# Layer 1 of a graph layer with experts: the gathered groups of a chunk at four fixed tiles

## The chip, the cores and the metric

The kernel runs on one core of a Trainium2 chip as one launch. The metric is the time of the whole launch on the device in microseconds (us), as the median of several executions. The core has five engines with an instruction queue each: PE (TensorE), DVE (VectorE), ACT (ScalarE), POOL (GpSimd) and SP (SyncE, which only issues transfers and waits). Each works through its queue in order; semaphores tie them together.

## The reference, cut to what matters

A graph network of two layers on 6250 nodes with 256 features and 206,250 edges sorted by destination, and after it a layer of eight experts of which each row uses two. The change lies in the sums over edges of the first graph layer:

```python
def _gcn_layer(x, W, b, src, dst, norm, n_nodes):
    xt = x @ W
    msg = xt[src] * norm[:, None]
    agg = jax.ops.segment_sum(msg, dst, num_segments=n_nodes)
    return jax.nn.relu(agg + b)
deg_out = jax.ops.segment_sum(edge_weight, src, num_segments=N_NODES)
deg_in = jax.ops.segment_sum(edge_weight, dst, num_segments=N_NODES)
norm = edge_weight * jax.lax.rsqrt(deg_out[src] * deg_in[dst] + EPS)
h6 = _gcn_layer(h5_all, W6, b6, src, dst, norm, N_NODES)
h7 = _gcn_layer(h6, W7, b7, src, dst, norm, N_NODES)
out = h7 @ Wp + bp
```

## The kernel before, in words

The edges are cut into tiles of 128. Layer 1 sums them in two ways at the same time, inside one loop that is written out in full.

The first 720 tiles are made dense. Thirty tiles (`CT`) are a chunk, and there are 24 chunks. For each tile DVE makes one-hot matrices (`tile_one_hots`, L1092 to L1094), ACT makes two further weighted parts from them (`tile_parts`, L1460), PE multiplies them into a bank (`build_tile`, L1714, three products), and DVE adds the bank into the chunk's adjacency buffer `adj` (`add_tile`, L1112). DVE loads the places of ten adds into registers ahead of every tenth tile (`tile_offsets`, L1099). PE builds two tiles ahead: at tile t it waits for the add of tile t and builds tile t + 2. The buffer has two halves. While a chunk is built in one half, PE applies the chunk before it, which is in the other, in 26 steps of one or two products with the features (`apply_step`, L1722). The steps lie at tiles 3 to 28 of the chunk under construction, so that tiles 29, 0, 1 and 2 have no apply step. SP stores each finished chunk to HBM for layer 2 (`store_chunk`, L617, 3307.5 KB). ACT clears an applied half in four slices (`zero_chunk`, L1452) at tiles 12, 20, 27 and 29. The first slice waits until the chunk's store has landed, and the first add of the next chunk waits for the last slice.

The remaining edges are summed in groups of eight tiles. POOL gathers the rows of a group by eight indirect DMAs (`gathers`, L805) into a ring of four groups; a slot comes free when PE has summed its group. DVE makes a group's matrices (`next_matrix`, L1122 to L1128), PE multiplies (`sums`, L1736, 16 matmuls), ACT copies the result (`copy_sums`, L1443), PE merges it with what the group before has left over (`combine`, L1746 and L1748), ACT copies that (`copy_rows`, L1449), and SP stores it (`store_group`, L602). `copy_rows` and `store_group` of a group both wait until the store of the group before has landed.

In the loop 96 groups lie beside the 720 tiles. `GROUP_AT` puts eight of them on every 60 tiles, one every seven tiles from tile 2, and `COMBINE_AFTER` puts the combine three tiles behind the sums. In a chunk with an even number (first kind) the sums therefore stand at its tiles 2, 9, 16 and 23, in one with an odd number (second kind) at tiles 0, 7, 14 and 21. ACT has its `copy_sums` one tile later than PE has the sums, and DVE makes the matrix of the next group at the tile of the sums. The order at one tile is, on PE: build, apply step, sums, combine; on ACT: parts of the tile three ahead, `copy_sums`, `copy_rows`, zero slice.

Behind the loop 16 more groups and the end of the last chunk's apply follow (the tail), then layer 2, which reads the stored chunks back, and the experts.

Of the kernel before, what the change touches and what calls it, by code (L numbers as in the profile page):

```python
# [21 lines left out]
GPI = 8  # L22
# [10 lines left out]
CT = 30  # L33
# [1 line left out]
TW = 7  # L35
LOOP_GROUPS = 96
STEP_FROM = 3
GROUP_AT = [7 * s + 2 for s in range(GPI)]
COMBINE_AFTER = 3
EARLY_PAIRS, LOOP_PAIRS, TAIL_FROM = 9, 22, 4  # L40
MERGED_PAIRS = 10, 11
PAIR_SLOTS = 4
# [34 lines left out]
def gnn_moe_kernel(nc, A):  # L77
# [32 lines left out]
    with ExitStack() as ctx:  # L110
# [361 lines left out]
        def flag(eng):  # L472
            eng.wait_ge(setup_done, SETUP_DONE)
            return eng.value_load(bad_i[0:1, 0:1], min_val=0, max_val=1)

        def chunk_slot(it, u):

            return 2 * it - 1 + u // CT, u % CT - STEP_FROM
# [75 lines left out]
        def _(sp):  # L554
# [106 lines left out]
            with sp.If(bad < 1):  # L661
# [6 lines left out]
                for it in range(LOOP_GROUPS // GPI):  # L668
                    for u in range(2 * CT):
                        c, step = chunk_slot(it, u)  # L670
                        if u - COMBINE_AFTER in GROUP_AT:
                            n = it * GPI + GROUP_AT.index(u - COMBINE_AFTER)
                            store_group(0, n)
                        if step == 0 and c >= 0:
                            store_chunk(c)
                        if step == STEPS and c >= 0:
                            store_rows(0, c)
# [178 lines left out]
        def _(dve):  # L856
# [499 lines left out]
            with dve.If(bad < 1):  # L1356
                dve.wait_ge(scalars_made, 1)
                dve.memset(cm[:, :, GROWS + 1:], 0.0)
                next_matrix(0, 0)
                for t in range(OH_RING):  # L1360
                    tile_one_hots(t)
                for it in range(LOOP_GROUPS // GPI):
                    for u in range(2 * CT):
                        t = it * 2 * CT + u
                        if t % LOADED == 0:
                            offs = tile_offsets(t)
                        add_tile(t, offs[t % LOADED])
                        if t + OH_RING < DT:
                            tile_one_hots(t + OH_RING)
                        if u in GROUP_AT:  # L1370
                            n = it * GPI + GROUP_AT.index(u) + 1
                            next_matrix(0, n)

                def merge_rows(L):
                    dve.wait_ge(applied[L], SLICES * CHUNKS)
# [7 lines left out]
                for k in range(TAIL):  # L1383
                    if k == TAIL_FROM:
                        merge_rows(0)
                    n = LOOP_GROUPS + k + 1
                    if n < L1_GROUPS:
                        next_matrix(0, n)
                    for b in TAIL_PAIRS[k]:
                        tail_pair(b)  # L1390
# [27 lines left out]
        def _(act):  # L1418
# [191 lines left out]
            with act.If(bad < 1):  # L1610
# [6 lines left out]
                for it in range(LOOP_GROUPS // GPI):  # L1617
                    for u in range(2 * CT):
                        c, step = chunk_slot(it, u)
                        if it * 2 * CT + u + OH_RING < DT:  # L1620
                            tile_parts(it * 2 * CT + u + OH_RING)
                        if u - 1 in GROUP_AT:
                            copy_sums(0, it * GPI + GROUP_AT.index(u - 1))
                        if u - COMBINE_AFTER in GROUP_AT:
                            n = it * GPI + GROUP_AT.index(u - COMBINE_AFTER)
                            copy_rows(0, n)
                        if c >= 0:
                            chunk_copies(c, step)
                for k in range(TAIL):
                    n = LOOP_GROUPS + k  # L1630
                    copy_sums(0, n)
# [48 lines left out]
        def _(pe):  # L1680
# [215 lines left out]
            with pe.If(bad < 1):  # L1896
                for t in range(2):
                    build_tile(t)
                for it in range(LOOP_GROUPS // GPI):
                    for u in range(2 * CT):  # L1900
# [4 lines left out]
                            build_tile(t + 2)  # L1905
                        if c >= 0 and 0 <= step < STEPS:
                            apply_step(0, c, step)
                        if u in GROUP_AT:
                            n = it * GPI + GROUP_AT.index(u)
                            sums(0, n)  # L1910
                        if u - COMBINE_AFTER in GROUP_AT:
                            n = it * GPI + GROUP_AT.index(u - COMBINE_AFTER)
                            combine(0, n)
                pe.wait_ge(added, DT)
                for k in range(TAIL):
                    n = LOOP_GROUPS + k
# [105 lines left out]
```

## Time and profile before

| | us |
|---|---|
| median of 3 runs (3756.7 to 3762.29) | 3757.43 |
| the profiled execution | 3768.03 |
| its span, first to last instruction | 3766.2 |
| PE busy (share of the span) | 2956.5 (79%) |
| DVE busy | 1993.1 (53%) |
| ACT busy | 1382.1 (37%) |
| POOL busy | 1988.1 (53%) |

The page cuts the span in 40 equal slices of 94 us and gives the busy share in tenths. The loop with the change fills about slices 6 to 18 of these, counted from one:

```profile
PE   4577289988999989996579888888988664588885
DVE  7999886777777777752102333333333354333332
ACT  5577355555555555542201111111111110354443
POOL 0000177665655665666277777777777672133332
PEclk9989699999999999998899998888988865799998
```

PEclk is the TensorE clock that was granted, in tenths of full speed. A busy PE is not a PE at its peak: matmuls are pipelined, and their ends are modelled. In the rows further down, a time in the first column counts from the start of the span, and what stands in brackets is the engine's idle time before the row and what ended it.

### The profile page before, as it was taken

The numbers are of one execution on the slowest core, as the hardware profiler recorded it, in microseconds if no ns is written. First come the engines' busy times: TensorE is split into PE (matmuls) and PEld (weight loads), VectorE is DVE, ScalarE is ACT, GpSimd is POOL, SyncE is SP. The second block draws the span as 40 slices with busy tenths as digits, with TensorE's granted clock in tenths as the row PEclk, the third lists the DMA queues.
The fourth block names the chain that finished last, engine by engine and source line by source line (L and its number), as shares of the span: only waits on it lengthen the run. The fifth ranks groups of instructions, "written<-read, shape, count | busy, mean of one in ns | idle before, by whom it ended". The sixth has DMA issues, their size and how long they took to land.

```text
span 3766.2 us, 58587 instructions
## 1 busy us (share of the span) xinstructions
PE 2956.5 (79%) x17257; PEld 2013.8 (53%) x17257; DVE 1993.1 (53%) x7494; ACT 1382.1 (37%) x3705; POOL 1988.1 (53%) x2006
## 2 busy tenths in 40 slices
PE   4577289988999989996579888888988664588885
PEld 3456145555555555564356655555655422477774
DVE  7999886777777777752102333333333354333332
ACT  5577355555555555542201111111111110354443
POOL 0000177665655665666277777777777672133332
PEclk9989699999999999998899998888988865799998
DMA  3001355555544555557466666666666642233334
GB/s 102 0 18 36 91 170 161 163 164 163 162 140 150 161 165 161 165 176 235 121 184 197 200 200 202 202 201 202 193 199 198 213 126 71 56 60 57 58 59 104
DMA packets 208606, 535.63 MB, mean 142 GB/s; under 512 B 42924, under 2 KB 138436, under 8 KB 202052
## 3 DMA queue, kind: packets, MB, share of 16 engines
q0 software_dynamic: 105936, 263.26, 28.2%
q1 hardware_dynamic: 99796, 253.82, 19.4%
q10 hardware_dynamic: 2592, 15.16, 1.0%
q8 instruction: 131, 2.15, 0.2%
q14 instruction: 151, 1.24, 0.1%
HBM read 380.42 MB, written 158.05 MB: 143 GB/s over the span
## 4 chain that ended last, share of the span: by engine, by line
PE 38%; DVE 19%; DMA 17%; issue 9%; ACT 7%; POOL 6%; DVEq 2%; SPq 1%; ACTq 0%; POOLq 0%
PE bank L1722 15%; DMA acc<-arena 8%; PE bank L1714 6%; POOL arena L805 6%; DMA zrow<-zsum 5%; DVE arena L942 3%; ACT arena L1452 3%; PE bank L1746 3%; PE bank L1748 3%; PE bank L1736 2%; ACT arena L1460 2%; PE bank L1768 2%; PE bank L1863 2%; DMA zsum<-zc 2%; PE bank L1873 1%
## 5 line engine op out<-in xcount | busy, mean ns | idle before, releaser
L805 POOL DMA_INDIRECT arena<-table,src_i x1792 | 1719.2, 959 | 843.6 <-issue 514.0
L1722 PE MATMUL bank<-arena 128*128 128x257 f32 x4704 | 1215.0, 394 | 5.5 <-ACT zcd L1469 5.5
L1722 PEld LDWEIGHTS bank<-arena 128*128 128x128 f32 x4704 | 876.2, 196 | 227.0 <-issue 103.1
L1460 ACT ACTIVATE arena<-arena 128x128 bf16<-128x128 bf16 x1440 | 482.5, 393 | 295.4 <-DVE arena L1094 292.9
L1714 PE MATMUL bank<-arena 128*128 128x343 bf16 x2160 | 440.5, 313 | 187.0 <-ACT arena L1460 145.0
L1112 DVE TENSOR_TENSOR arena<-arena,bank 128x343 f32 x720 | 365.7, 508 | 345.0 <-PE bank L1714 264.0
L1714 PEld LDWEIGHTS bank<-arena 128*128 128x128 bf16 x2160 | 180.5, 97 | 426.9 <-issue 197.8
L852 POOL DMA_INDIRECT acc<-arena x105 | 168.0, 1600 | 346.3 <-ACT arena L1567 230.4
L1736 PE MATMUL bank<-arena,s_all 128*32 128x257 f32 x3584 | 264.0, 416 | 67.7 <-DMA arena<-table,src_i 52.8
L1686 PE MATMUL bank<-arena 128*128 128x150 bf16 x1616 | 188.0, 275 | 111.1 <-DVE arena L942 108.8
L1863 PE MATMUL bank<-arena 128*128 128x128 f32 x1680 | 224.3, 289 | 61.5 <-DVE arena L1277 61.3
L1443 ACT COPY zs<-bank 128x257 f32<-128x257 f32 x224 | 83.1, 371 | 504.7 <-PE bank L1736 490.6
L1122 DVE TENSOR_TENSOR arena<-iota_f,rel 128x256 bf16<-128x256 f32 x224 | 94.1, 420 | 296.2 <-PE bank L1748 270.1
L1863 PEld LDWEIGHTS bank<-arena 128*128 128x128 f32 x1680 | 207.3, 201 | 78.6 <-DVE arena L1277 78.3
L1449 ACT COPY zc<-bank 64x257 f32<-64x257 f32 x224 | 82.3, 368 | 441.3 <-PE bank L1748 414.5
L796 POOL PARTITION_ALL_REDUCE bad_all<-bad_f x1 | 0.4, 380 | 440.6 <-DVE bad_f L1084 440.6
L1094 DVE TENSOR_SCALAR arena<-iota_b,arena 128x128 bf16<-128x128 bf16 x720 | 231.3, 321 | 0.0
L1686 PEld LDWEIGHTS bank<-arena 128*128 128x128 bf16 x1616 | 143.0, 116 | 157.8 <-DVE arena L942 153.8
L1092 DVE TENSOR_SCALAR arena<-iota_key,arena 128x343 bf16<-128x343 bf16 x720 | 226.0, 314 | 0.0
L1873 PE MATMUL bank<-arena 128*128 128x256 f32 x840 | 202.2, 384 | 0.0
L1736 PEld LDWEIGHTS bank<-arena,s_all 128*32 128x32 f32 x3584 | 98.8, 115 | 187.7 <-issue 94.0
L1093 DVE TENSOR_SCALAR arena<-iota_b,arena 128x128 bf16<-128x128 bf16 x720 | 189.7, 263 | 0.0
(216 smaller groups left out, 3420.4 us busy)
## 6 DMA issues: line engine op xcount, KB each, us to landing
chunks<-arena SPq DMA_DIRECT2D x24, 3307.5 KB
arena<-chunks SPq DMA_DIRECT2D x22, 3307.5 KB, 13.2
arena<-table,src_i POOLq DMA_INDIRECT x1792
zsum<-zc SPq DMA_DIRECT2D x224, 64.2 KB
arena<-sorted_x SPq DMA_DIRECT2D x105, 132.5 KB, 2.1
zrow<-zsum SPq DMA_DIRECT2D x50, 257.0 KB, 4.5
arena<-in_W ACTq DMA_DIRECT2D x16, 512.0 KB, 14.1
arena<-chunks ACTq DMA_DIRECT2D x2, 3307.5 KB, 19.0
```

What stands on the lines that cost most here:

```text
L805: pool.indirect_dma_start(gat[:, r, j, :], None, table[L], bass.IndirectOffsetOnAxis(ap=src_i[:, col:col + 1], axis=0)).then_inc(gathered[ ...
L1092: dve.tensor_scalar(ohk[:, r], iota_key[:, 0:KEYS], key[:, t:t + 1], None, ALU.is_equal)
L1093: dve.tensor_scalar(ohl[:, r], iota_b[:, :], lo_f[:, t:t + 1], None, ALU.is_equal)
L1094: dve.tensor_scalar(parts[:, r, 0], iota_b[:, :], lo_f[:, t:t + 1], w3f[:, 0, t:t + 1], ALU.is_equal, ALU.mult).then_inc(onehot_made, 1)
L1112: dve.tensor_tensor(win, win, ps_b[t % 2].rearrange("p (h w) -> p h w", w=TW), ALU.add).then_inc(added, 1)
L1460: last = act.activation(parts[:, r, i], ohl[:, r], ACT.Copy, scale=w3f[:, i, t:t + 1])
L1686: last = pe.matmul(ps_do, oh_lo[:, r, j // TI, :, j % TI], whi[:, r, j // TI, :, :, j % TI].rearrange("p i n -> p (i n)"), start=False, st ...
L1714: last = pe.matmul(ps_b[t % 2], parts[:, t % OH_RING, i], ohk[:, t % OH_RING], start=(i == 0), stop=(i == 2))
L1722: last = pe.matmul(ps_ap, adj[:, c % 2, h, 0:P], xp[:, h], start=(h == 0), stop=(h == XB_ALL - 1))
L1736: last = pe.matmul(ps_seg[q * WIN:(q + 1) * WIN, :], s_mat[:, r, q * TQ + j], gat[:, r, q * TQ + j], start=(j == 0), stop=(j == TQ - 1))
L1863: last = pe.matmul(ps_h[j % 2][:, c], w1_e[:, j % 2, k, c * P:(c + 1) * P], xeT[:, j % 2, k], start=(k == 0), stop=(k == KD - 1))
L1873: last = pe.matmul(ps_y[j % 2], hs[:, j % 2, c], w2_e[:, j % 2, c], start=(c == 0), stop=(c == HC - 1))
```

## The change

The four groups of every chunk stand at the same tiles, whatever the chunk's number: sums at tiles 0, 1, 13 and 16 of the chunk, their combines at tiles 1, 2, 15 and 18. At one tile PE and ACT now do the combine side of one group before the sums side of the next, and ACT does both behind its zero slice. `copy_sums` stands at the tile of the sums on ACT. DVE makes the matrices at tiles 6, 9, 20 and 24, each for the group two further on, and makes two ahead of the loop instead of one; in the tail the first turn has none left to make. SP's stores move with the combines.

```diff
-GROUP_AT = [7 * s + 2 for s in range(GPI)]
-COMBINE_AFTER = 3
+SUMS_AT, COMBINE_AT, MATRIX_AT = (0, 1, 13, 16), (1, 2, 15, 18), (6, 9, 20, 24)
...
+        def groups_at(places, t):
+
+            c, u = divmod(t, CT)
+            return [4 * c + places.index(u)] if u in places else []
+
# SP
-                        if u - COMBINE_AFTER in GROUP_AT:
-                            n = it * GPI + GROUP_AT.index(u - COMBINE_AFTER)
+                        for n in groups_at(COMBINE_AT, it * 2 * CT + u):
                             store_group(0, n)
# DVE
                 next_matrix(0, 0)
+                next_matrix(0, 1)
...
-                        if u in GROUP_AT:
-                            n = it * GPI + GROUP_AT.index(u) + 1
-                            next_matrix(0, n)
+                        for n in groups_at(MATRIX_AT, t):
+                            next_matrix(0, n + 2)
...
-                    if n < L1_GROUPS:
+                    if k and n < L1_GROUPS:
                         next_matrix(0, n)
# ACT
-                        if u - 1 in GROUP_AT:
-                            copy_sums(0, it * GPI + GROUP_AT.index(u - 1))
-                        if u - COMBINE_AFTER in GROUP_AT:
-                            n = it * GPI + GROUP_AT.index(u - COMBINE_AFTER)
-                            copy_rows(0, n)
                         if c >= 0:
                             chunk_copies(c, step)
+                        for n in groups_at(COMBINE_AT, it * 2 * CT + u):
+                            copy_rows(0, n)
+                        for n in groups_at(SUMS_AT, it * 2 * CT + u):
+                            copy_sums(0, n)
# PE
-                        if u in GROUP_AT:
-                            n = it * GPI + GROUP_AT.index(u)
+                        for n in groups_at(COMBINE_AT, t):
+                            combine(0, n)
+                        for n in groups_at(SUMS_AT, t):
                             sums(0, n)
-                        if u - COMBINE_AFTER in GROUP_AT:
-                            n = it * GPI + GROUP_AT.index(u - COMBINE_AFTER)
-                            combine(0, n)
```

## Rows read from the trace of the kernel before

**Rows 1.** Windows of L1714 by chunk: window, length, PE and PEld busy, clock, DMA, GB/s.
```profile
467.63:508.49 40.86, 19.41 (x92) 6.88 (x91) 0.94 0.44 113
508.49:557.41 48.92, 18.09 (x91) 7.62 (x91) 1.00 0.58 180
557.41:609.65 52.24, 18.09 (x91) 7.39 (x91) 1.00 0.58 178
...
961.85:1015.37 53.52, 18.78 (x90) 7.51 (x91) 0.97 0.49 148
...
1527.46:1576.86 49.40, 18.10 (x91) 7.61 (x91) 1.00 0.53 165
1576.86:1630.10 53.24, 18.55 (x91) 7.44 (x91) 0.97 0.49 149
```

**Rows 2.** Timeline of PE, chunk 10 (first kind): start, length, what ran, idle before.
```profile
960.18 0.60 PE L1714 MATMUL bank<-arena 128*128 128x343 bf16 x3
961.85 0.61 PE L1714 MATMUL bank<-arena 128*128 128x343 bf16 x3 [1.06 <-DVE arena L1112]
...
976.69 0.60 PE L1714 MATMUL bank<-arena 128*128 128x343 bf16 x3
...
979.48 0.61 PE L1714 MATMUL bank<-arena 128*128 128x343 bf16 x3 [0.32 <-DVE arena L1112]
...
981.93 0.60 PE L1714 MATMUL bank<-arena 128*128 128x343 bf16 x3
...
984.48 0.61 PE L1714 MATMUL bank<-arena 128*128 128x343 bf16 x3
...
987.58 0.60 PE L1714 MATMUL bank<-arena 128*128 128x343 bf16 x3 [1.62 <-ACT arena L1460]
...
998.99 0.60 PE L1714 MATMUL bank<-arena 128*128 128x343 bf16 x3 [0.17 <-ACT arena L1460]
...
1001.46 0.60 PE L1714 MATMUL bank<-arena 128*128 128x343 bf16 x3 [1.01 <-ACT arena L1460]
```

**Rows 3.** Timeline of PE, chunk 11 (second kind).
```profile
1015.37 0.61 PE L1714 MATMUL bank<-arena 128*128 128x343 bf16 x3 [1.08 <-DVE arena L1112]
1015.91 1.08 PE L1736 MATMUL bank<-arena,s_all 128*32 128x257 f32 x16
...
1019.74 0.60 PE L1714 MATMUL bank<-arena 128*128 128x343 bf16 x3 [0.42 <-ACT arena L1460]
...
1022.38 0.61 PE L1714 MATMUL bank<-arena 128*128 128x343 bf16 x3
...
1023.70 0.60 PE L1714 MATMUL bank<-arena 128*128 128x343 bf16 x3
...
1026.31 0.60 PE L1714 MATMUL bank<-arena 128*128 128x343 bf16 x3
...
1028.72 0.61 PE L1714 MATMUL bank<-arena 128*128 128x343 bf16 x3
```

**Rows 4.** Timeline of ACT, chunks 10 and 11.
```profile
963.46 0.69 ACT L1460 ACTIVATE arena<-arena 128x128 bf16<-128x128 bf16 x2 [0.33 <-DVE arena L1094]
...
967.25 0.37 ACT L1443 COPY zs<-bank 128x257 f32<-128x257 f32 x1 [0.15 <-PE bank L1736]
...
984.85 1.99 ACT L1452 COPY arena<-zero 128x2160 f32<-128x2160 f32 x1
...
1035.89 1.98 ACT L1452 COPY arena<-zero 128x2160 f32<-128x2160 f32 x1
```

**Rows 5.** Timeline of SP, chunk 11: its store of the finished chunk.
```profile
1023.55 0.58 SPq L617 DMA_DIRECT2D chunks<-arena  x1
```

**Rows 6.** Tile view of zsum in the loop: the stores' time to landing.
```profile
DMA to landing us min/median/max: 2.2/2.9/3.7
```

**Rows 7.** Timeline of POOL, start of the loop: the sixteenth gather.
```profile
473.50 0.95 POOL L805 DMA_INDIRECT arena<-table,src_i  x1 [0.30 <-issue]
```

**Rows 8.** Timeline of PE, start of the loop: the build at tile 2.
```profile
470.26 0.60 PE L1714 MATMUL bank<-arena 128*128 128x343 bf16 x3 [0.47 <-DVE arena L1094]
```

## The prediction

> **What bounds the kernel now.** I read the page's slices first. In the loop PE is at nine tenths and more, DVE, ACT and POOL at five to eight tenths, so that what PE waits for in the loop is what can be won. Then I cut the loop into chunks, at the build of each chunk's tile 0 [rows 1]. Chunks 1 to 22 come in two lengths by turns. The eleven of the first kind (even numbers) run from 52.24 us in chunk 2 to 53.24 us in chunk 22, mean 52.92; the eleven of the second kind from 48.92 us in chunk 1 to 49.40 us in chunk 21, mean 49.04. The work is the same, only the places of the groups differ, so that a place is worth up to 3.9 us a chunk. Third, PE's timeline in one chunk of each kind, with what ended each idle time.
>
> A plain tile takes 1.31 us on PE (1022.38 to 1023.70) [rows 3]. Sums add 1.10 us to one (1026.31 to 1028.72 is 2.41), a combine adds 1.24 us (981.93 to 984.48 is 2.55) [rows 2]. Three waits recur in the first kind. At tile 9 the builds are 2.79 us apart (976.69 to 979.48), ended by DVE's add; the 1.10 us of sums there lie inside the wait for DVE's ten offsets. At tile 13 they are 3.10 us apart (984.48 to 987.58), 1.62 us of it idle on ACT: the combine at tile 12 holds ACT's copy back, and the zero slice of 1.99 us behind it [rows 4] stands ahead of the parts that PE needs. At tile 21 it is the same, 2.47 us (998.99 to 1001.46). At the chunk's end the builds are 1.67 us apart (960.18 to 961.85). From chunk 10 on, chunks of the first kind have a granted clock of 0.97 (a piece of the chunk at the level of 1.2 GHz) where the others have 1.00, and they are 53.5 us instead of 52.
>
> **The change part by part: a chunk of the new order.** Instructions and bytes stay the same; only places move. I lay a chunk out from the durations above, in us from the build of its tile 0.
>
> *Tiles 0 to 3.* Sums start 0.54 behind the build and last 1.08 [rows 3], so tile 1 begins at 1.55. Its combine needs ACT's copy of these sums, 0.37 long and 0.15 behind the sums [rows 4]: it starts at 2.1, not 2.05, and ends at 3.35. Before, three tiles lay between; now there is one build, and that covers all but this. With the second sums tile 2 begins at 4.45. Its build (0.54) and the same copy end at 5.0, the combine at 6.2. Tile 3 without a group takes 1.40 (1019.74 to 1022.38 is 2.64, less a combine), so tile 4 could begin at 7.6. Here the change adds a wait. ACT's copy of the second combine waits until the first group's store has landed: first combine 3.35, copy 3.75, store issued 3.9, landing 2.9 later [rows 6], copy done at 7.2. Queued behind it on ACT are the parts of two activations, 0.69 [rows 4], which PE needs for tile 4: 7.9, and with the hand-over tile 4 begins at 8.0. With a landing of 2.2 it begins at 7.6, with 3.7 at 8.8. I take 8.0, by the median.
>
> The Trainium skill, "DMA: Bandwidth & Descriptors", section "Anatomy of one DMA — SWDGE (gpsimd) path", gives a small transfer a fixed 2.0 us plus its bytes at 436 GB/s, by which I estimate 2.15 us for this store of 64.2 KB. By it tile 4 would begin at 7.6, and the kernel would be some 9 us faster than I say; the measured 2.9 is on another queue than the page's fit, and I stay with it.
>
> *Tiles 4 to 12.* Five plain tiles to 14.55. At tile 9 the wait for the offsets stays at 2.79, since DVE still has a matrix just ahead of it, but no sums use it now. That costs 1.10 against the first kind. Tiles 10 and 11 take 2.45 (979.48 to 981.93): tile 12 begins at 19.8, tile 13 at 21.1.
>
> SP has the chunk's store behind both group stores: the second copy ends at 7.2, its store follows, the chunk's store is issued at about 7.9. In chunk 11 it was issued at 1023.55 [rows 5], 8.2 behind tile 0, and ACT's first zero slice began 12.34 later, at 1035.89 [rows 4]; so it lands within 12.3. Here it lands by 20.2, where the slice could start at 19.9. Slice (2.0) and parts (0.69) end at 22.95. Tile 13 has sums and lasts until 23.5, so nothing waits: the 1.62 us of tile 13 go, and 0.5 us of cover is left.
>
> *Tiles 13 to 29.* 13 with sums to 23.5, 14 plain to 24.8, 15 with a combine to 27.35, 16 with sums to 29.8, 17 plain, 18 with a combine to 33.65, 19 plain to 34.95. The zero slice of tile 20 can start when the apply of tile 19 is done. Nothing but tiles 20 and 21 covers it: parts 0.69, slice 1.99, parts 0.69 put tile 22 at 38.35, a wait like that of the first kind. The slice of tile 27 has no group near it. Seven plain tiles end at 47.5, tile 29 (1.67) at 49.2. The granted clock should be 1.00, as in the second kind, which also begins with sums at tile 0. DVE's matrices lie beside PE at new places; at tiles 6, 20 and 24 a plain tile follows. POOL needs 8 × 1.25 us (0.95 and 0.30 between [rows 7]) for each group's gathers and has a chunk's length for each slot, as before.
>
> *The start.* The second group's sums now stand at tile 1 of chunk 0. Its last gather, the sixteenth, starts at 473.50 [rows 7]. With 0.95 and a landing of 2.2 to 3.7 (nearest row: the stores) the sums can start at 476.4 (475.7 to 477.2) and tile 2 at 477.5, where it was built at 470.26 [rows 8]. Nothing hides these 7.2, and the sums that leave tiles 2 and 9 give back little, as those stand in waits. I take a loss of 6.5 (5 to 8) in chunk 0. The matrix made ahead of the loop stands beside ACT's first zero slices and costs nothing; uncovered, it would be 1 us. The tail keeps its shape: its gathers are released by its own sums, which move with the end of the loop.
>
> *The sum.* First kind 52.92 to 49.2, eleven times: −41. Second kind 49.04 to 49.2, twelve times with chunk 23: +2. Start: +6.5. Together −33 us. Against the profiled execution's own 3768.0 that is 3735; the median of the runs shown is 3757.4, 10.6 us shorter, and I take the same difference from it: 3724.
>
> **The rivals.**
>
> *More is won (−70 us, 3687).* PE's work at tiles 0 to 2 gives DVE and ACT time, and the waits at tiles 9 and 21 shrink towards those of the second kind, by 1.6 a chunk: 23 × 1.6 = 37 more. For it: the second kind has hardly a wait at 21. Against it: there sums stand at 21.
>
> *The places don't matter much (about 3754, no change).* Waits only move: the store's landing at 3.7 (+0.8 at tile 4) and half a microsecond more at tiles 9 and 13 take back 1.3 × 23 = 30. A variant comes from the Trainium skill, "TensorE: Matmul & The Clock Gate", section "HAM oscillation": idle gaps send the clock down and each is paid for again. If the idle at tiles 9 and 21 did this in each chunk, it would cost what chunks 10 and 2 differ by, 1.3 × 23 = 30, the same end; against it, chunk 2 has both gaps with a clock of 1.00.
>
> *Slower: the chunk's store lands behind the zero slice (3786).* ACT then holds the slice, all parts behind it and so PE's builds. The point from which it costs is a landing of 12.8 after the issue. From 14.2 on, all that I expect to win is gone; at 15.5 it is 2.7 × 23 = 62 lost, which gives 3786. For it: POOL gathers two groups without a pause from tile 0 on, beside this store. Against it: in the second kind too gathers run beside it, and it lands within 12.3.
>
> **How the numbers follow.** Forecast 0.50: 3724, with its own range 3706 to 3742 (about 0.8 us a chunk either way, the span of tile 4). More won 0.22, no change 0.14, slower 0.14. The range that leaves out no more than 2 in 10 goes from 3690, into the first rival, to 3764, past the second. A measurement of this kernel can tell about 0.2% (7.5 us) from no change. Faster takes the forecast, the first rival and a little of the second's near side: 0.74; same 0.12; slower 0.14.
>
> **What would show it.** Right: every chunk from 1 to 22 lasts about 49.2 and the lengths by turns are gone; the clock is 1.00 in each; the wait at tile 13 is gone; tile 4 waits 0.4 on ACT; the wait at tile 9 stays and stands open; chunk 0 is 6.5 longer. Wrong: chunks of 47.6 or 50.5 and more, a first zero slice released by the chunk's store, or a loop that is shorter while the tail takes it back.

## The result: slower by 1.6%

| | before | after |
|---|---|---|
| median beside each other, 8 runs each, us | 3757.78 | 3818.16 |
| lowest and highest, us | 3751.53, 3768.15 | 3808.59, 3833.61 |
| the profiled execution, us | 3768.03 | 3816.0 |
| its span, us | 3766.2 | 3814.2 |

The ratio is 1.0163, with a 95% interval of 1.0141 to 1.0184. The forecast was 3724 with a range to 3764, and faster at 0.74: it was wrong in sign.

The page's busy times are the first thing to see. DVE, ACT and POOL have moved by 6 us or less, so the work is the same. PE's busy time grew by 23.8 us (2956.5 to 2980.3), which is about half of the 48.0 by which the span grew: half was lost in waiting, and half in the same products taking longer.

```profile
span 3814.2 us, 58587 instructions
PE 2980.3 (78%) x17257; PEld 2041.2 (54%) x17257; DVE 1987.9 (52%) x7494; ACT 1382.6 (36%) x3705; POOL 1986.4 (52%) x2006
```

The windows by chunk show where (after, build of each tile 0, now L1716; columns as in [rows 1]): chunks 0, 1, 2, 3, 10, 21 and 22.

```profile
468.46:519.84 51.38, 21.96 (x91) 7.19 (x91) 0.77 0.44 111
519.84:575.80 55.96, 20.29 (x90) 8.17 (x91) 0.88 0.56 170
575.80:630.14 54.34, 18.99 (x90) 8.10 (x91) 0.94 0.50 152
630.14:681.82 51.68, 18.80 (x90) 8.07 (x91) 0.97 0.50 156
...
1001.93:1056.05 54.12, 19.46 (x91) 8.23 (x91) 0.94 0.47 149
...
1585.47:1637.17 51.70, 18.80 (x91) 7.98 (x91) 0.97 0.49 155
1637.17:1691.43 54.26, 19.11 (x91) 8.16 (x91) 0.94 0.47 149
```

Chunks 0 to 22 took 1162.5 us before (467.63 to 1630.10 in [rows 1]) and take 1223.0 after: 60.5 more, which is the whole difference of the medians (60.4). The two profiled executions differ by less, 48.0, because that of before lies 10.3 over its median and that of after 2.2 under; what comes behind tile 0 of chunk 23 took 2136.1 in the one and 2122.8 in the other. That rest lies between 2107 and 2144 in the traces of all the kernels below that do the whole work, so that a single execution's time says less of the loop than its windows do. The 60.5 have three parts. Chunk 0 is 10.5 longer (51.38 against 40.86), chunk 1 is 7.0 longer (55.96 against 48.92), and chunks 2 to 22 have a mean of 53.12 where it was 51.08: 2.04 × 21 = 43. Every chunk was to last 49.2, and none does. Lengths by turns are still there, and the granted clock, which was to be 1.00, is 0.94 and 0.97.

Chunk 10 on PE (after, timeline: start, length, what ran, idle before) is to be held against [rows 2]. Tile 9 begins with the build at 1016.07, tiles 10 to 13 with those at 1022.22, 1024.77, 1026.49 and 1028.42:

```profile
1016.07 0.60 PE L1716 MATMUL bank<-arena 128*128 128x343 bf16 x3
1016.51 1.03 PE L1724 MATMUL bank<-arena 128*128 128x257 f32 x4
1022.22 1.04 PE L1716 MATMUL bank<-arena 128*128 128x343 bf16 x3 [4.68 <-DVE arena L1115]
1023.05 1.92 PE L1724 MATMUL bank<-arena 128*128 128x257 f32 x4
1024.77 1.07 PE L1716 MATMUL bank<-arena 128*128 128x343 bf16 x3
...
1026.49 1.07 PE L1716 MATMUL bank<-arena 128*128 128x343 bf16 x3
...
1028.42 0.60 PE L1716 MATMUL bank<-arena 128*128 128x343 bf16 x3
```

Two losses lie in it. From the build at tile 9 to the next it is 6.15 us, with PE idle for 4.68 on DVE's add; before it was 2.79. And behind that idle time the same four apply products take 1.92 instead of 1.03 and a build 1.04 to 1.07 instead of 0.60: PE runs at the 1.2 GHz level until 1028.42. DVE's own timeline of that stretch shows why the add is late, if one reads the hole in it:

```profile
1015.98 0.41 DVE L1131 TENSOR_TENSOR s_all<-arena,w_sb 128x256 f32<-128x256 bf16 x1
1021.65 0.51 DVE L1115 TENSOR_TENSOR arena<-arena,bank 128x343 f32 x1 [5.26 <-issue]
```

DVE has finished its matrix, has nothing to wait for ("issue") and does nothing that counts as busy for 5.26 us. What runs in the hole is the load of the ten offsets, which the page doesn't list as DVE's work; the view of its line has it as DVEq. Its length in the whole launch (count, ns min/median/max, first to last start), before and then after:

```profile
L1099 DVEq TENSOR_LOAD <-off_i x72: 1061/2300/3984, 454.0 to 1658.9; - x72
```
```profile
L1102 DVEq TENSOR_LOAD <-off_i x72: 1061/2296/5853, 455.8 to 1725.2; - x72
```

The same 72 loads, most at the same two lengths, and a maximum that grew. One by one: before, in chunk 10 and in chunk 11, and after, in chunk 10 and in chunk 11.

```profile
L1099 DVEq TENSOR_LOAD <-off_i x1: 2295/2295/2295, 976.4 to 976.4; - x1
L1099 DVEq TENSOR_LOAD <-off_i x1: 3722/3722/3722, 1027.3 to 1027.3; - x1
```
```profile
L1102 DVEq TENSOR_LOAD <-off_i x1: 5550/5550/5550, 1015.9 to 1015.9; - x1
L1102 DVEq TENSOR_LOAD <-off_i x1: 4337/4337/4337, 1070.4 to 1070.4; - x1
```

To read these four one needs the chunk's store on SP: first before, chunk 10 (chunk 11 is [rows 5], issued at 1023.55), and then after, chunk 10, with the store's median time to landing in after, from the view of its transfers.

```profile
961.97 0.42 SPq L617 DMA_DIRECT2D chunks<-arena  x1
```
```profile
1009.49 0.58 SPq L621 DMA_DIRECT2D chunks<-arena  x1
chunks<-arena SPq DMA_DIRECT2D x24, 3307.5 KB, 11.9
```

In the first kind of before the store was issued right at tile 0 and had landed by about 974; the load at 976.4 came after it and took 2.30. In the second kind the load at 1027.3 fell into the store's flight and took 3.72, at a tile where it takes 1.06 without a store. After the change the store stands behind two group stores, flies from about +8 to +20 in every chunk, and the load at +14 falls into it in every chunk. That is an agreement in time, in two kernels. Whether the store is the cause, the experiments tell.

### The profile page after: what moved, and what is told of

The parts are those of the page before. It is cut to its first block, busy times and chain, and to the rows that moved or that the text cites. A ratio compares the mean times of both kernels' runs of the same rounds, so it can differ in the third digit from the quotient of the medians.

```text
span 3814.2 us, 58587 instructions
## 1 busy us (share of the span) xinstructions
PE 2980.3 (78%) x17257; PEld 2041.2 (54%) x17257; DVE 1987.9 (52%) x7494; ACT 1382.6 (36%) x3705; POOL 1986.4 (52%) x2006
## 3 DMA queue, kind: packets, MB, share of 16 engines
q1 hardware_dynamic: 99796, 253.82, 19.2%
q10 hardware_dynamic: 2592, 15.16, 1.0%
q8 instruction: 131, 2.15, 0.2%
## 4 chain that ended last, share of the span: by engine, by line
PE 27%; POOL 20%; issue 15%; DMA 15%; DVE 15%; ACT 5%; DVEq 2%; SPq 1%; POOLq 0%; ACTq 0%
POOL arena L808 18%; PE bank L1724 9%; DMA acc<-arena 7%; PE bank L1716 6%; DMA sorted_x<-arena 4%; DVE arena L945 3%; PE bank L1738 3%; DVE arena L1115 2%; PE bank L1865 2%; DMA zrow<-zsum 2%; ACT arena L1455 2%; PE bank L1748 2%; PE bank L1875 1%; PE bank L1750 1%; POOL sorted_x L816 1%
## 5 line engine op out<-in xcount | busy, mean ns | idle before, releaser
L1724 PE MATMUL bank<-arena 128*128 128x257 f32 x4704 | 1243.8, 401 | 5.5 <-ACT zcd L1472 5.5
L1724 PEld LDWEIGHTS bank<-arena 128*128 128x128 f32 x4704 | 896.0, 200 | 235.5 <-issue 104.5
L1716 PE MATMUL bank<-arena 128*128 128x343 bf16 x2160 | 462.9, 326 | 214.1 <-DVE arena L1115 119.8
L1716 PEld LDWEIGHTS bank<-arena 128*128 128x128 bf16 x2160 | 194.2, 101 | 445.8 <-DVE arena L1115 202.0
L1738 PE MATMUL bank<-arena,s_all 128*32 128x257 f32 x3584 | 273.1, 427 | 143.6 <-DMA arena<-table,src_i 128.7
L1865 PEld LDWEIGHTS bank<-arena 128*128 128x128 f32 x1680 | 205.0, 199 | 81.9 <-DVE arena L1280 81.7
L1688 PEld LDWEIGHTS bank<-arena 128*128 128x128 bf16 x1616 | 142.0, 116 | 156.7 <-DVE arena L945 152.8
## 6 DMA issues: line engine op xcount, KB each, us to landing
chunks<-arena SPq DMA_DIRECT2D x24, 3307.5 KB, 11.9
arena<-chunks SPq DMA_DIRECT2D x22, 3307.5 KB, 13.4
zsum<-zc SPq DMA_DIRECT2D x224, 64.2 KB
arena<-chunks ACTq DMA_DIRECT2D x2, 3307.5 KB, 19.8
```

Source lines behind the costliest of these rows:

```text
L1688: last = pe.matmul(ps_do, oh_lo[:, r, j // TI, :, j % TI], whi[:, r, j // TI, :, :, j % TI].rearrange("p i n -> p (i n)"), start=False, st ...
L1716: last = pe.matmul(ps_b[t % 2], parts[:, t % OH_RING, i], ohk[:, t % OH_RING], start=(i == 0), stop=(i == 2))
L1724: last = pe.matmul(ps_ap, adj[:, c % 2, h, 0:P], xp[:, h], start=(h == 0), stop=(h == XB_ALL - 1))
L1738: last = pe.matmul(ps_seg[q * WIN:(q + 1) * WIN, :], s_mat[:, r, q * TQ + j], gat[:, r, q * TQ + j], start=(j == 0), stop=(j == TQ - 1))
L1865: last = pe.matmul(ps_h[j % 2][:, c], w1_e[:, j % 2, k, c * P:(c + 1) * P], xeT[:, j % 2, k], start=(k == 0), stop=(k == KD - 1))
```

## The experiments

Each experiment stands beside runs of the kernel before on the same chip. Before takes 3755.75 to 3775.16 from chip to chip, so ratios are to be compared and not times.

Theory A: the register load is stretched by the chunk's store while it is in flight, and the long gap on PE then costs a second time by the clock. Rival B: DVE is late by the matrix that now stands at tile 9. Rival C: POOL's gathers, which now begin two groups at once, take the load's way.

**The store first.** The chunk's store goes to SP's queue ahead of the group stores, at the chunk's tile 0, as the first kind had it.

```diff
+                        if u % CT == 0 and c >= 0:
+                            store_chunk(c)
                         for n in groups_at(COMBINE_AT, it * 2 * CT + u):
                             store_group(0, n)
-                        if step == 0 and c >= 0:
-                            store_chunk(c)
```

> The changed kernel with one edit: SP issues the finished chunk's store at tile 0, ahead of the group stores, not behind two of them. Theory (store): DVE's load of ten offsets at tile 10 is slow because the 3.3 MB store reads SBUF at the same time. Then the store is over by about +11 us, the load of tile 10 falls from 4.0 and 5.5 us to about 1.1 and 2.3 us, the wait at tile 9 from 5.45 to 2.8 us, the half clock at tiles 10 to 12 goes, a chunk goes from 53.1 to about 49.2 us, and the kernel to about 3732 us (3715 to 3750). Rival (gathers): the load is slow because POOL now gathers two groups without a pause; the gathers stay, so load, chunk and time stay: 3818 us. Rival (matrix): the load is slow because of the matrix made just ahead of it at tile 9; that stays too: 3818 us.

Measured: 3898.88 against 3775.16, ratio 1.0332 (1.0299 to 1.0365). The load did what A says, and the time did the opposite. The load at tile 10 fell to 1.06 and 2.30 in the chunks with a store, and the step of tile 9 to 2.24. But tile 3 now takes 8.03 us instead of 1.88, and a chunk 56. SP, ACT and PE of chunk 10 (timeline):

```profile
1024.66 0.42 SPq L621 DMA_DIRECT2D chunks<-arena  x1
1028.45 10.70 SPq L606 DMA_DIRECT2D zsum<-zc  x2
1038.14 0.37 ACT L1452 COPY zc<-bank 64x257 f32<-64x257 f32 x1 [8.23 <-DMA zsum<-zc]
1039.25 1.02 PE L1716 MATMUL bank<-arena 128*128 128x343 bf16 x3 [7.15 <-ACT arena L1463]
1040.06 1.92 PE L1724 MATMUL bank<-arena 128*128 128x257 f32 x4
```

The first group's store of 64.2 KB was issued at 1028.45, 3.8 behind the chunk's store, and ACT's `copy_rows` of the second group, which waits for its landing, ran at 1038.14: 9.7 us at most for what takes 2.5 in the same chunk of after (the landings of the group stores here and below are read from the updates of their semaphore in the trace). Over chunks 2 to 22 it is 8.1 to 9.6 here and 2.5 to 3.3 in after. The new places put that wait on the path, which the old ones, seven tiles apart, didn't. So a small store behind the big one lands late. B falls as the cause of the long load: the matrix stands just ahead of it as it did. C doesn't fall by this run, as the load now begins at 1047.1 and the last of the two groups' sixteen gathers at 1045.31.

**The matrix later.** A test of B by itself: the matrix of tile 9 goes to tile 11.

```diff
-SUMS_AT, COMBINE_AT, MATRIX_AT = (0, 1, 13, 16), (1, 2, 15, 18), (6, 9, 20, 24)
+SUMS_AT, COMBINE_AT, MATRIX_AT = (0, 1, 13, 16), (1, 2, 15, 18), (6, 11, 20, 24)
```

> The changed kernel with the matrix of tile 9 made at tile 11, behind the load of the offsets at tile 10 in place of ahead of it. Theory (store) and rival (gathers): the load still lasts 4.0 and 5.5 us; DVE comes to it up to 1 us earlier, and the matrix delays the adds behind it: 3795 to 3825 us. Rival (matrix): the load falls to 1.1 and 2.3 us, the kernel to about 3732 us.

Measured: 3776.0 against 3775.16, ratio 1.0017 (1.0000 to 1.0034). The load stays long, at 6.2 to 7.6 and 3.8 to 4.0 in the two kinds of chunk, so the matrix doesn't make it so. It does stand ahead of the load on DVE: without it DVE comes to the load 1.4 us earlier (4.9 behind the store's issue instead of 6.3, medians), tiles 9 to 12 take 9.47 instead of 11.07, and a chunk lasts 51.45 instead of 53.12. The time came out below the range that A gave: its "up to 1 us" for the order on DVE was too small.

**The old kernel with a late store.** If A holds, the first kind of before must become slow when only its store is moved into the load. In before, the chunk's store is issued at step 3 (tile 6) instead of step 0; in the second kind that changes nothing, as no group store lies between these tiles there.

```diff
-                        if step == 0 and c >= 0:
+                        if step == 3 and c >= 0:
                             store_chunk(c)
```

> The kernel before, with SP's store of the finished chunk moved from tile 3 to tile 6 of its order. In chunks of the second kind nothing changes (no group store lies between). In the first kind it now stands behind the group store of tile 5, so that it is issued at about +11 us in place of +0.1. Theory (store): the first kind's load at tile 10 goes from 2.3 to about 5.5 us, its chunks from 53 to 56 or 58 us, of which up to 2 us is the zero slice of tile 12 that waits for the later landing: 3795 to 3815 us. Rivals (gathers, matrix): the load stays at 2.3 us, only the zero slice's wait is paid: 3757 to 3780 us.

Measured: 3843.7 against 3775.16, ratio 1.0196 (1.0161 to 1.0232). The windows of chunks 10 and 11:

```profile
999.02:1059.26 60.24, 19.07 (x90) 7.86 (x91) 0.94 0.42 131
1059.26:1108.22 48.96, 18.10 (x90) 7.61 (x90) 1.00 0.55 167
```

The first kind goes from 53.5 [rows 1] to 60.2, with loads of 8.3 to 8.7 us instead of 2.30 and the clock at 0.94; the second kind is untouched. Tile 9 takes 8.94 there (mean) instead of 2.79, and ACT's zero slices wait for the later store for no more than 1.2 us in the whole loop, so it isn't they. It is A without any of the new places, and stronger than expected: the load of 2.30 grows by up to 6.4 us when it begins 2.5 us behind the store's issue, where it grows by 3.2 in chunk 10 of after, 6.4 us behind it.

**Fifteen offsets at a time.** The load is moved out of the store's way: fifteen offsets at tiles 0 and 15 of a chunk instead of ten at 0, 10 and 20.

```diff
+        OFFS = 15
...
-                    off_i[0:1, t:t + LOADED], [mybir.EngineType.DVE], min_val=0, max_val=P,
+                    off_i[0:1, t:t + OFFS], [mybir.EngineType.DVE], min_val=0, max_val=P,
...
-                        if t % LOADED == 0:
+                        if t % OFFS == 0:
                             offs = tile_offsets(t)
-                        add_tile(t, offs[t % LOADED])
+                        add_tile(t, offs[t % OFFS])
```

> The changed kernel with DVE's offsets loaded fifteen at a time, at tiles 0 and 15, in place of ten at tiles 0, 10 and 20. At tile 15 (about +25 us) the store has landed, while gathers of the third group run. Theory (store): no wait at tile 9, the load at tile 15 lasts 1 to 3.5 us, a chunk about 48 us (47.5 to 49), the kernel 3690 to 3730 us. Rival (gathers): the load at tile 15 is slow as well, 4 to 7 us: 3780 to 3818 us. Rival (matrix): as the store theory, since no matrix stands just ahead of tile 15.

Measured: 3723.46 against 3775.16, ratio 0.9869 (0.9843 to 0.9895). The line of the load, and the waits of ACT in the loop (engine, line, waited for: us in total, times, longest):

```profile
L1103 DVEq TENSOR_LOAD <-off_i x48: 1539/3387/3779, 455.2 to 1607.6; - x48
ACT arena L1456 <- DMA chunks<-arena: 30.6, 22, 2.5
ACT zc L1453 <- DMA zsum<-zc: 29.6, 23, 2.0
```

No load is stretched but one, by 0.4. Tile 9 takes 1.30, the clock of chunks 2 to 22 is 1.00 in most (0.97 in three), and they have a mean of 48.44. What stands open now is the wait that the prediction had 0.5 us of cover for: ACT's first zero slice waits for the chunk's store, and tile 13 takes 3.44 instead of 2.41.

**The store from ACT's queue.** The small stores wait in the first experiment: is that the order within SP's queue? The change with the chunk's store issued by ACT at tile 0.

```diff
# SP
-                        if step == 0 and c >= 0:
-                            store_chunk(c)
...
# ACT
+                        if u % CT == 0 and c >= 0:
+                            act.wait_ge(added, CT * (c + 1))
+                            act.dma_start(chunks[c * P:(c + 1) * P, :], adj[:, c % 2].rearrange("p h w -> p (h w)")
+                                          ).then_inc(chunk_stored, 16)
```

> The changed kernel with the finished chunk's store issued at tile 0 from ACT's queue, so that it is as early as in e1_store_first but not ahead of the group stores in SP's queue. Theory (order in one queue): in e1 the 64 KB group store lands only 9.6 us after its issue because it stands behind the 3.3 MB store in the same queue. Here it lands in 2 to 4 us, the load of offsets at tile 10 lasts 1.1 and 2.3 us, a chunk about 48.1 us (e1's 56.3 less 6.2 at tile 3 and 2.0 of half clock), the ratio to before about 0.985. Rival (bandwidth): the big store takes the DMA engines, from whichever queue it comes; the group store lands after 9 us again, a chunk about 56 us, ratio 1.033.

Measured: 3887.46 against 3755.75, ratio 1.0356 (1.0337 to 1.0375). The bytes went to another queue (page, part 3: packets, MB, share):

```profile
q1 hardware_dynamic: 96484, 175.92, 13.6%
q10 hardware_dynamic: 5904, 93.06, 6.4%
```

In after q10 had 15.16 MB and q1 253.82. And the wait is still there (ACT, one chunk):

```profile
1042.40 0.37 ACT L1450 COPY zc<-bank 64x257 f32<-64x257 f32 x1 [8.96 <-DMA zsum<-zc]
```

The theory of one queue's order falls. A big store holds back the landing of a small one that is issued behind it, from whichever of the two queues. In this run the small one lands 8.6 to 10.4 us after its issue, and 0.4 to 2.3 us after the big one has landed, in every chunk from 2 to 22. The Trainium skill, "DMA: Bandwidth & Descriptors", section "Queues, rings and completion order", says that a DMA's semaphore increment lands only after every earlier write of the same DMA engine, across its queues. The trace agrees with it: in none of these 21 chunks does the small store land ahead of the big one from the other queue. It shows landing times and not the order of the writes themselves.

**The old places with fifteen offsets.** How much of the gain of fifteen offsets belongs to the places, and how much to the load?

```diff
 # before
+        OFFS = 15
...
-                        add_tile(t, offs[t % LOADED])
+                        add_tile(t, offs[t % OFFS])
```

> The kernel before with DVE's offsets loaded fifteen at a time, at tiles 0 and 15, the same edit as in e4_offsets_15. It asks whether the new places are worth anything once no load of offsets meets the chunk's store. Theory (the places are worth about 2 us a chunk, as the sum of the prediction had it): the old places come to 50 to 51 us a chunk, ratio 0.990 to 1.003, clearly over e4's 0.987. Rival (all of e4's gain is the loads'): ratio as e4, 0.987 or less.

Measured: 3758.03 against 3755.75, ratio 1.0005 (0.9995 to 1.0015); chunks 2 to 22 have a mean of 51.25. In the old places the edit is worth nothing. So 51.25 − 48.44 = 2.8 us a chunk are the places' own, once no load meets the store.

**The start spread.** Fifteen offsets, and in chunks 0 and 1 the groups at places that POOL and PE can keep up with.

```diff
+START_AT = {(SUMS_AT, 0): (2, 9, 16, 23), (COMBINE_AT, 0): (5, 12, 19, 26), (MATRIX_AT, 0): (6, 13, 20, 27),
+            (SUMS_AT, 1): (0, 6, 13, 16), (COMBINE_AT, 1): (1, 8, 15, 18)}
...
             c, u = divmod(t, CT)
+            places = START_AT.get((places, c), places)
```

> e4_offsets_15 with other places for the groups of chunks 0 and 1 alone: sums of chunk 0 at tiles 2, 9, 16, 23 and of chunk 1 at tiles 0, 6, 13, 16. Theory (start): in chunks 0 and 1 the second group's sums at tile 1 wait for POOL's gathers, which come one group in 10 us; spread out, chunk 0 goes from 51.9 to about 41.5 us and chunk 1 from 50.5 to about 48.5 us, 12 us in all, ratio about 0.984. Rival: the gathers are late anyway and the wait moves on to chunk 2: no gain, 0.987.

Measured: 3699.82 against 3755.75, ratio 0.9852 (0.9835 to 0.9868). Chunk 0 falls to 45.9 (51.9 with fifteen offsets alone), chunk 1 to 49.7. Chunk 0 doesn't come back to the 40.9 of before, though its sums stand where before had them; its clock is 0.83 where it was 0.94 [rows 1]. What keeps it down there was not found.

**All three.** The last kernel, with the chunk's store issued by ACT at tile 0 as above.

```diff
 # fifteen offsets, the start spread
-                        if step == 0 and c >= 0:
-                            store_chunk(c)
 # and on ACT, at u % CT == 0: the store
```

> The new places with all three: the chunk's store from ACT's queue at tile 0, offsets fifteen at a time, the spread start. Neither load of offsets (tiles 0 and 15) meets the store then, and the first zero slice no longer waits for it: chunk about 47.5 us, ratio about 0.975 (0.970 to 0.982). If the store of e5 still holds the group stores back, 1.02 and more.

Measured: 3856.76 against 3755.75, ratio 1.0268 (1.0251 to 1.0285). Tile 3 takes 8.23, a chunk about 55.7. The store at tile 0 costs the same with the load out of its way, so that its price is the wait for the group store and the slow tiles behind it (tiles 4 and 5 take 2.53 and 2.01).

**A small store in the same place.** The deciding run for A: the change with everything where it is, and only the chunk's store cut to 3 of its 49 blocks (203 KB instead of 3307.5), together with the loads that read it back in layer 2. Layer 2 then leaves out most of what it should sum, so of this kernel only the loop is read.

```diff
-                sp.dma_start(chunks[c * P:(c + 1) * P, :], adj[:, c % 2].rearrange("p h w -> p (h w)")
+                sp.dma_start(chunks[c * P:(c + 1) * P, 0:3 * AWID], adj[:, c % 2, 0:3].rearrange("p h w -> p (h w)")
...
```

> The changed kernel with the chunk's store, and layer 2's loads of it, cut to 3 of 49 blocks (203 KB in place of 3307 KB), so that layer 2 sums something else; only the loop is read. Places, order and waits stay as in the changed kernel. Theory (store): the load of ten offsets at tile 10 lasts 1.1 and 2.3 us though it comes at the same place, some 14 us into the chunk, with the same matrix ahead of it and the same gathers; the builds at tile 9 are 2.2 to 2.8 us apart in place of 5.45, the half clock goes, a chunk is 48 to 49.2 us in place of 53.1. Rivals (gathers, matrix): 4.0 and 5.5 us, 53 us.

Measured: one execution alone, 3675.94. The load's line, and the windows of chunks 2 and 3:

```profile
L1102 DVEq TENSOR_LOAD <-off_i x72: 1061/1872/2316, 454.7 to 1605.7; - x72
...
568.01:616.27 48.26, 18.11 (x91) 7.70 (x91) 1.00 0.45 117
616.27:663.94 47.67, 18.09 (x90) 7.72 (x91) 1.00 0.41 105
```

The longest of 72 loads is 2.32, where it was 5.85. In chunks 2 to 22 tile 9 takes 2.33, tiles 10 to 12 take 3.76 instead of 5.62, the clock is 1.00, and the mean is 48.02. Matrix, gathers, group stores and places are those of the change: with the bytes of the store goes all that was lost in these chunks, and with it rival C, as in chunk 10 the load comes 14.1 us behind tile 0, with the gathers beside it until 21.2, and takes 2.30. Chunk 0 stays long, at 50.68. Theory A is shown by this run and by the late store in before, from both sides.

**Offsets 18 and 12.** Is the 3.60 us of tile 13 in the spread kernel the load at tile 15, which DVE reaches there? Eighteen offsets at tile 0 and twelve at tile 18.

```diff
-        OFFS = 15
+        OFFS = (0, 18), (18, 12)
...
-                        if t % OFFS == 0:
-                            offs = tile_offsets(t)
-                        add_tile(t, offs[t % OFFS])
+                        for first, n in OFFS:
+                            if t % CT == first:
+                                offs = tile_offsets(t, n)
+                        add_tile(t, offs[t % CT % OFFS[1][0]])
```

> e7_spread_start with eighteen offsets loaded at tile 0 and twelve at tile 18, in place of fifteen at tiles 0 and 15. At tile 15 DVE has nothing in hand, and the builds at tile 13 are 3.6 us apart where sums alone would make it 2.4. At tile 18 the combine of tile 15, the sums of 16 and the combine of 18 have given DVE some 3 us of lead. Theory: the wait of 1.2 us at tile 13 goes and at most 0.5 comes back at tile 16 to 18, a chunk about 47.8 us in place of 48.8, ratio 0.977 to 0.982. Rival: a load of eighteen at tile 0 costs more at the chunk's start than that, ratio 0.985 or more.

Measured: 3726.48 against 3767.99, ratio 0.9895 (0.9864 to 0.9925). It was not the load: tile 13 still takes 3.47, and tile 29 grew to 2.58 by the longer load ahead of tile 0. A miss. What is left is the zero slice behind the chunk's store, which the next run tries.

**The store between the two group stores.** The spread kernel with the chunk's store at tile 2, behind the first group's store and ahead of the second's. It should land before the zero slice wants it, and hold back only a group store for which nobody waits before tile 15.

```diff
                         c, step = chunk_slot(it, u)
+                        if step == -1 and c >= 0:
+                            store_chunk(c)
                         for n in groups_at(COMBINE_AT, it * 2 * CT + u):
                             store_group(0, n)
-                        if step == 0 and c >= 0:
-                            store_chunk(c)
```

> e7_spread_start with the chunk's store issued at tile 2 from SP, behind the first group store and ahead of the second. In e4 ACT's first zero slice waits for the chunk's store in 22 chunks, 30.6 us in all. Theory: the first group store is on its way 0.5 us before the big one and lands in 2 to 4 us, as in the second kind of the kernel before, where the two follow each other as well; the second lands late, but the next to wait for it is the copy at tile 15. The big store lands at about +16.5, ahead of the slice, no load of offsets meets it, a chunk about 47.3 us in place of 48.8, ratio about 0.977 (0.973 to 0.982). Rival: a group store issued that close ahead is held back by the big one too, as in e1 and e5: ACT waits some 8 us for it, a chunk 55 us, ratio 1.02 and more.

Measured: 3691.45 against 3770.1, ratio 0.9802 (0.9755 to 0.9849), the fastest kernel here that does the whole work, faster than before and after. SP, the zero slice and the load in chunk 11, and the window of that chunk:

```profile
998.92 0.48 SPq L610 DMA_DIRECT2D zsum<-zc  x1
999.45 1.51 SPq L625 DMA_DIRECT2D chunks<-arena  x1
1013.81 1.98 ACT L1459 COPY arena<-zero 128x2160 f32<-128x2160 f32 x1
L1106 DVEq TENSOR_LOAD <-off_i x1: 3384/3384/3384, 1014.3 to 1014.3; - x1
995.02:1042.35 47.33, 18.09 (x90) 7.83 (x91) 1.00 0.53 169
```

The store goes 0.53 us behind the first group's store and doesn't hold that one back: it lands within 2.0 to 3.2 us, and tile 3 takes 1.68. The second group's store, behind it, takes 9.8 to 11.5, and nobody waits for it. The zero slice finds the store landed, the wait of ACT for `chunks` is gone from the loop's waits, and tile 13 takes 2.41. Chunks 2 to 22 have a mean of 47.70.

**The spread kernel again**, unchanged, on the same chip as the run before.

> e7_spread_start once more, beside e11_store_between on the same chip: 0.985 of the kernel before, chunk 48.8 us.

Measured: 3715.9 against 3770.1, ratio 0.9856 (0.9830 to 0.9881), where it was 0.9852 the first time. The store between is worth about half a per cent on top of it (0.9802 against 0.9856), though the two intervals overlap. The windows are the better evidence: chunks 2 to 22 have a mean of 48.47 in this repeat (48.77 the first time) against 47.70, which is 0.77 us a chunk on the same chip, and tile 13 takes 3.26 against 2.41.

## Why the prediction was wrong

*The step that failed: the wait at tile 9.* The text says that "the wait for the offsets stays at 2.79, since DVE still has a matrix just ahead of it". That duration came from the first kind [rows 2], whose store had landed some 2.5 us before the load. The same text has the new store in flight from 7.9 to 20.2 and tile 9 from 14.55, and never lays the one beside the other. The steps of tile 9 are 5.45 on average over chunks 2 to 22 and not 2.79: 2.66 a chunk, and 3.1 against the kernel with the small store (2.33). The sign stood in the trace of before: 72 loads of one instruction with a minimum of 1.06, a median of 2.30 and a maximum of 3.98; and its second kind, whose store is issued 8.2 behind tile 0 as the new one is, has the long ones.

*Its second price, the clock.* Tiles 10 to 12 were 3.76 in the sum and are 5.62: 1.86 more, in the stretch that begins at the 1.2 GHz level behind 3.98 us (mean) of idle time. The prediction had this as a variant of a rival, at 1.3 us a chunk and from the idle times at tiles 9 and 21 as they were, and argued against it by chunk 2 of before, with both gaps at 1.00. It was right on the old gaps and didn't see that one would grow: the low stretch of chunk 10 of before lies at 964.30 to 967.70 (clock 0.50, and 1.00 in the rest of the chunk), behind its tiles 0 and 1 and not behind tile 9 or 21. The Trainium skill, "TensorE: Matmul & The Clock Gate", section "HAM oscillation", has idle gaps that send the clock down and are paid for again each time; the trace agrees, with 1.92 for 1.03 behind the 4.68 us of idle time. None of the four priced cases was what happened. Together the load and the clock are 53.12 − 48.02 = 5.1 us a chunk. Against the forecast, 53.12 − 49.2 is 3.92 a chunk, or 82 of the 93 us by which chunks 0 to 22 missed it (−33 said, 60.5 measured); the other 11 are chunks 0 and 1.

*The start: mis-sized.* Taken as 6.5 us in chunk 0, it is 10.5 there and 7.0 in chunk 1, of which the prediction had nothing. PE of chunk 0 at tile 1 and of chunk 1 at tile 0 (after, timeline):

```profile
477.29 1.94 PE L1738 MATMUL bank<-arena,s_all 128*32 128x257 f32 x16 [4.78 <-DMA arena<-table,src_i]
...
519.84 1.04 PE L1716 MATMUL bank<-arena 128*128 128x343 bf16 x3 [1.31 <-DVE arena L1115]
520.81 1.94 PE L1738 MATMUL bank<-arena,s_all 128*32 128x257 f32 x16
```

The second group's rows came at 477.29, where 476.4 (475.7 to 477.2) was said: just past the range. But the sums then run at 1.2 GHz (1.94 against the 1.08 of [rows 3]), the clock of the chunk is 0.77, and chunk 1 begins at the low level too. In chunk 0 PE has no apply products, and the old places gave it sums at tiles 16 and 23; the new ones leave it little behind tile 18. That this is why the clock is low at 519.84 is argued and not tested by itself; spreading the groups took chunk 0 from 51.9 to 45.9. Another part of chunk 1's 7.0 is the wait at tile 9, which every chunk from there on has: the chunks of its kind have a mean of 52.07.

*What was right.* Means over chunks 2 to 22 of after: tile 0 takes 1.55 as predicted, tile 1 takes 2.72 for 2.9, tile 2 takes 1.72 for 1.75, tile 3 takes 1.88 for 1.8; tile 13 takes 2.41 without a wait, tiles 15, 16 and 18 take 2.55, 2.42 and 2.55, tile 29 takes 1.67. Tiles 20 and 21 take 2.95 together for 3.4: there the sum was too dear. The store is issued 7.56 behind tile 0 in chunk 10 (said: 7.9) and lands, by the median of 11.9, at 19.5 (said: by 20.2), so that the rival of a zero slice behind the store didn't come true in after. With the load out of the way its margin proved as thin as said: there tile 13 waits for it. One number was right by luck: the landing of 2.9 in [rows 6] is that of the 22 `zsum<-zcd` stores of 128.5 KB, one a chunk, as the view has none for the group stores. These took 2.0 to 4.8 in before, with a median of 2.9 too.

Tile 4 of chunk 10, with SP's group store, ACT's copy that waits for its landing, and the build (after, timelines):

```profile
1005.83 3.61 SPq L606 DMA_DIRECT2D zsum<-zc  x2
1008.44 0.37 ACT L1452 COPY zc<-bank 64x257 f32<-64x257 f32 x1 [1.14 <-DMA zsum<-zc]
1009.55 0.60 PE L1716 MATMUL bank<-arena 128*128 128x343 bf16 x3
```

Tile 4 was said to begin at 8.0. It begins 7.62 behind tile 0 (1001.93) in this chunk and 7.87 on average over chunks 2 to 22. The landing was at most 2.6 here (1005.83 to 1008.44), and has a median of 2.7 over these chunks where I took 2.9. By the estimate of 2.15 from the Trainium skill, "DMA: Bandwidth & Descriptors", section "Anatomy of one DMA — SWDGE (gpsimd) path", tile 4 was to begin at 7.6. The trace agrees on tile 4 of chunk 10 and not on the landing: in chunks 2 to 22 this store takes 2.5 to 3.3, and the measured times decide.

Without the store's effect the chunk is 48.0 where 49.2 was predicted, so the places are worth the 1.9 a chunk that they were forecast to be and somewhat more: 2.8 with fifteen offsets in both orders (51.25 to 48.44). The places were good, and the move of a store that came with them was not.

## What to carry to other kernels

When a transfer is moved, list what its flight will now lie over, register loads and the landings of small transfers too, and not only who waits for it. Look at the minimum and the maximum of an instruction's duration, not at its median: one that always does the same thing and varies fourfold has reasons to be looked for (here two, the number of its first tile and the store in flight). Its time in a new place can go past the maximum of the old places, as it did here (5.85 against 3.98). A hole in an engine's timeline that ends in "issue" isn't free time; look up what the engine's queue did in it.

## What the runs showed of the hardware

- A load of ten values from SBUF into DVE's registers takes 1.06 or 2.3 to 2.5 us, one of fifteen 1.55 or 3.4 to 3.6, with no chunk's store in flight. The short times fall on first tiles whose number is a multiple of 20 with ten values and of 60 with fifteen, hence where four bytes times the tile number is a multiple of 16; the loads of twelve (0.87 or 2.74) and of eighteen (1.57, or 4.1 and more) follow the same rule. That the address decides was not tried by itself. The Trainium skill, "Runtime: NRT & Kernel Launch", section "Instruction fetch mechanics", gives a register load about 200 ns a register, for loads from HBM. These loads from SBUF are near it at their longer times, 0.23 us for each value, and not at their shorter ones, 0.07 to 0.11.
- With a store of 3307.5 KB in flight, a load of 1.06 becomes one of 3.7 to 4.3. A load of 2.30 becomes one of 5.5 when it begins 6.4 us behind the store's issue, and of up to 8.7 when it begins 2.5 behind it: in three kernels it then ends 10.7 to 12.5 us behind the store's issue, about when the store lands (11.2 to 13.3). What the two share is open: the store's bytes were shown to matter, and where they meet the load was not.
- A store of 64.2 KB issued 3.8 us behind the big one lands 8.1 to 9.6 us after its issue instead of 2.5 to 3.3, and behind one from ACT's queue 8.6 to 10.4. Issued 0.53 us ahead of it, it isn't held back (2.0 to 3.2).
